# A new order for the drain of an attention and expert kernel: shifts and value products first, spare banks, other groups

### Which function is being tuned?

```python
# 16 sequences of 128 tokens, width 128, 16 heads of 8, 8 experts of hidden width 512
x = x + tanh(g_xattn) * (softmax(q k^T / sqrt(8)) v @ wo.T + bo)     # q from layernorm(x); k, v from ctx
xf = layernorm(x).reshape(2048, 128)
top1 = argmax(xf @ gate_w.T + gate_b, axis=-1)                       # one expert per token
y = for each token: relu(xf @ w1[top1].T + b1[top1]) @ w2[top1].T + b2[top1]
x = x + tanh(g_ffn) * y
```

### What does the change do?

- The groups of batches are 4, 4, 3, 2 and 3 instead of 4, 4, 4, 2 and 2. The third group's choice and rank come directly after the last round.
- Both halves of the last batch's shifted scores, and then the value products of batches 14 and 15, come before the residuals of batches 13 to 15. The value products of batch 15 go to bankA[0], the ranks of groups 2 to 4 and the counts to bankA[1], and x2 and its transpose of the last batches to the banks of the shifted scores and to bankU. The normalised attention has three buffers.
- The transposed residual of the last three batches waits for the attention, not for the eviction of x2. VectorE normalises x2 for batches 8 to 15. GpSimd's scatters of groups 1 to 4 all stand behind its last normalisation.
- Padding: SyncE 4, ScalarE 3, and GpSimd 1 as an indirect scatter. SyncE waits for the table of block rows only, which takes one step fewer.

The core of the diff:

```diff
-GROUPS = [(0, 4), (4, 8), (8, 12), (12, 14), (14, 16)]
-LOOP_GROUPS = 3
-SEED_ROUND, CHOOSE_ROUND, RANK_ROUND, PLACE_ROUND = 7, 9, 9, 10
+GROUPS = [(0, 4), (4, 8), (8, 11), (11, 13), (13, 16)]
+NEWTON_GROUPS = 3
+SEED_ROUND, CHOOSE_ROUND, RANK_ROUND, PLACE_ROUND = 4, 6, 6, 7
 COPIED_RANKS = 2
...
-        def rank_cols(k):
-            return slice(2 * T, 2 * T + NE * len(bats(k)))
+        def rank_place(k):
+            at = 2 * T if k < COPIED_RANKS else (k - COPIED_RANKS) * CB * NE
+            return bankU if k < COPIED_RANKS else bankA[1], slice(at, at + NE * len(bats(k)))
+        count_at = bankA[1][:, 3 * CB * NE:3 * CB * NE + NE]
+        def x2_place(b):
+            return bankX[:, 128:256] if b < NB - 2 else bankC_[2 * b - 2 * NB + 5][:, 0:D]
+        def x2T_bank(b):
+            return bankX if b < NB - 3 else [bankC_[0], bankC_[2], bankU][b - NB + 3]
+        def group_at(i, step_round):
+            ks = [k for k in range(len(GROUPS)) if i < NB and i == GROUPS[k][1] - 1 + step_round]
...
-            sp.wait_ge(block_rows, 2)
+            sp.wait_ge(block_rows, 1)
...
-                    sp.wait_ge(padded, 16 * 6)
-                    sp.wait_ge(padded_pool, 16 * 2)
+                    sp.wait_ge(padded, 16 * (NE - 1))
+                    sp.wait_ge(padded_pool, 16)
                     sp.wait_ge(scattered, 16 * NB)
...
             def scatter(k, first=0, last=CB):
                 pool.wait_ge(slot_done, k + 1)
                 for b in bats(k)[first:last]:
-                    if k < LOOP_GROUPS:
+                    if k < COPIED_RANKS:
                         pool.wait_ge(xn2_pool, b + 1)
-                    elif k == LOOP_GROUPS:
-                        pool.wait_ge(xn2_act, b - GROUPS[k][0] + 1)
                     else:
-                        pool.wait_ge(xn2_dve, b - GROUPS[k][0] + 1)
+                        pool.wait_ge(xn2_dve, b - GROUPS[COPIED_RANKS][0] + 1)
...
             for b in range(OWN_NORM):
                 normalise(b)
-                k, part = b // CB - 1, b % CB
-                if k < 0:
-                    continue
-                if part == 0:
-                    invert_std(k)
-                elif part == 1:
-                    logits(k)
-                    norm2(bats(k)[0:2])
-                    if k:
-                        scatter(k - 1, 2, 4)
-                elif part == 2:
-                    norm2(bats(k)[2:4])
-                else:
-                    scatter(k, 0, 2)
+                if b in (4, 8, 11):
+                    invert_std([4, 8, 11].index(b))
+                if b in (5, 9, 12):
+                    logits([5, 9, 12].index(b))
+                if b in (5, 6, 9, 10):
+                    norm2((b - 5, b - 4) if b % CB == 1 else (b - 4, b - 3))
+                if b in (7, 9):
+                    scatter(0, b - 7, b - 5)
                 if b == 6:
                     pool.wait_ge(ld_b2, 16)
                     pool.tensor_scalar(experts[:, :, W_B2:WCOPY], experts[:, :, W_B2:WCOPY],
                                        tg[:, 1:2], 0.0, ALU.mult, ALU.add).then_inc(b2g_done, 1)
-            logits(2)
-            scatter(1, 2, 4)
-            norm2(bats(2))
-            scatter(2)
-            scatter(LOOP_GROUPS)
-            pad_regions(pool, mybir.EngineType.Pool, 6, NE, padded_pool)
-            scatter(LOOP_GROUPS + 1)
+            for k in range(1, len(GROUPS)):
+                scatter(k)
...
+            pool.indirect_dma_start(sorted_dram, bass.IndirectOffsetOnAxis(ap=pad_idx[:, 0:1], axis=0), fill[:], None,
+                                    bounds_check=NROWS - 1, oob_is_err=False).then_inc(padded_pool, 16)
...
+            ev_mT(NB - 1)
+            exps(NB - 2, 1)
+            ev_x2(NB - 4)
+            exps(NB - 1, 0)
+            ev_x2T(NB - 4)
             exps(NB - 1, 1)
-            ev_x2(NB - 3)
-            ev_x2T(NB - 3)
-            ev_raw(NB - 3)
+            ev_sums(NB - 2)
+            ev_raw(NB - 4)
             def std_x2(k):
                 act.wait_ge(agg2, GROUPS[k][1])
                 act.activation(std2[:, cols(k)], mv2[:, cols(k), 1], ACT.Sqrt, bias=eps_col[:]).then_inc(std2_done, 1)
-            std_x2(LOOP_GROUPS)
-            ev_x2(NB - 2)
-            ev_x2T(NB - 2)
+            std_x2(NEWTON_GROUPS)
+            for b in (NB - 3, NB - 2):
+                ev_x2T(b)
+                ev_x2(b)
+            ev_raw(NB - 3)
+            ev_x2T(NB - 1)
+            ev_x2(NB - 1)
             ev_raw(NB - 2)
-            act.wait_ge(nmr2_done, 1)
-            for b in bats(LOOP_GROUPS):
-                act.activation(token_row[:, b, 0:D], token_row[:, b, D:2 * D], ACT.Identity,
-                               bias=nmr2[:, b:b + 1], scale=rstd2[:, b:b + 1]).then_inc(xn2_act, 1)
-            ev_x2(NB - 1)
-            ev_x2T(NB - 1)
             ev_raw(NB - 1)
-            std_x2(LOOP_GROUPS + 1)
-            pad_regions(act, mybir.EngineType.Activation, 4, 6, padded)
+            std_x2(NEWTON_GROUPS + 1)
+            pad_regions(act, mybir.EngineType.Activation, 4, NE - 1, padded)
...
-            def own_norm2(k):
-                s = cols(k)
-                dve.scalar_tensor_tensor(nmr2[:, s], mv2[:, s, 0], -1.0, rstd2[:, s], ALU.mult, ALU.mult).then_inc(nmr2_done, 1)
+            def norm2(*batches):
+                for b in batches:
+                    dve.tensor_scalar(token_row[:, b, 0:D], token_row[:, b, D:2 * D], mv2[:, b, 0:1], rstd2[:, b:b + 1],
+                                      ALU.subtract, ALU.mult).then_inc(xn2_dve, 1)
...
-            finish_attention(NB - 3)
+            choose(2)
+            invert(NB - 3)
+            normalise(NB - 3)
+            place(2)
             x2_stats(NB - 4)
-            choose(2)
-            finish_attention(NB - 2, 2)
-            x2_stats(NB - 3)
+            norm2(*bats(2))
+            for b in (NB - 2, NB - 1):
+                invert(b)
+                normalise(b)
             own_logits(3)
             choose(3)
-            own_norm2(3)
-            finish_attention(NB - 1)
+            x2_stats(NB - 3)
+            x2_stats(NB - 2)
+            norm2(*bats(3))
+            x2_stats(NB - 1)
             place(3)
-            x2_stats(NB - 2)
-            x2_stats(NB - 1)
             own_logits(4)
             choose(4)
-            for b in bats(4):
-                dve.tensor_scalar(token_row[:, b, 0:D], token_row[:, b, D:2 * D], mv2[:, b, 0:1], rstd2[:, b:b + 1],
-                                  ALU.subtract, ALU.mult).then_inc(xn2_dve, 1)
+            norm2(NB - 3)
             dve.wait_ge(count_mm, 1)
             dve.wait_ge(rank_mm, 5)
-            dve.tensor_tensor(steer[:, NBLK:NBLK + NE], bankU[:, 0:NE], cf[:, C_REG:C_REG + NE], ALU.add).then_inc(pad_rows, 1)
+            dve.tensor_tensor(steer[:, NBLK:NBLK + NE], count_at, cf[:, C_REG:C_REG + NE], ALU.add).then_inc(pad_rows, 1)
             place(4)
+            norm2(NB - 2, NB - 1)
+            dve.scalar_tensor_tensor(pad_idx[:], count_at[:, NE - 1:NE], float((NE - 1) * REGION), cf[:, C_TOK:C_TOK + 1],
+                                     ALU.add, ALU.add).then_inc(pad_idx_done, 1)
...
-            step(dve.tensor_tensor(bgone, ble, nblk[:].unsqueeze(1).to_broadcast([128, NBLK, NE]), ALU.mult))
+            step(dve.tensor_tensor(bgone, ble, coef[:].unsqueeze(1).to_broadcast([128, NBLK, NE]), ALU.mult))
+            step(dve.tensor_reduce(rowsum[:], bgone, axis=AX.X, op=ALU.add))
+            step(dve.tensor_tensor(browf[:], rowsum[:], cf[:, C_B128:C_B128 + NBLK], ALU.add))
+            dve.tensor_scalar(steer[:, 0:NBLK], browf[:], float(SPARE), None, ALU.min).then_inc(block_rows, 1)
...
-            step(dve.tensor_reduce(bgonef[:], bgone, axis=AX.X, op=ALU.add))
-            step(dve.scalar_tensor_tensor(bwithin[:], bgonef[:], -128.0, cf[:, C_B128:C_B128 + NBLK], ALU.mult, ALU.add))
-            step(dve.scalar_tensor_tensor(browf[:], bexpf[:], float(REGION), bwithin[:], ALU.mult, ALU.add))
-            dve.tensor_scalar(steer[:, 0:NBLK], browf[:], float(SPARE), None, ALU.min).then_inc(block_rows, 1)
...
-                    elif b <= OWN_NORM:
+                    elif b < NB - 1:
                         pe.wait_ge(sums_ev, b)
                     else:
-                        pe.wait_ge(attn_done, b)
+                        pe.wait_ge(max_done, 2 * NB)
                     pe.wait_ge(one_init, 1 + NG)
                 pe.wait_ge(exp_done, 2 * b + n + 1)
+                bank = bankU if b < NB - 1 else bankA[0]
                 for i in (2 * n, 2 * n + 1):
...
             def residual(b):
                 pe.wait_ge(attn_done, b + 1)
-                pe.wait_ge(mT_ev, min(NB, b + 4))
                 if b == 0:
                     pe.wait_ge(wo_g_done, 1)
                     pe.wait_ge(gate_c_done, 1)
+                elif b < NB - 2:
+                    pe.wait_ge(raw_ev, b)
+                if b < NB - 2:
```

(160 more changed lines are left out.)

11 lines of the change are left out of this document (8 added, 3 removed).

### What did one profiled run look like?

The page is one execution under the profiler, slowest core; times in us unless marked ns, Lnnn a source line. Parts: engine busy times, 40 slices in busy tenths (PEclk is TensorE's granted clock), DMA queues, the critical chain, the costliest instruction groups (busy, mean ns, idle before and its releaser), DMA issues.

```text
span 188.1 us, 6597 instructions
## 1 busy us (share of the span) xinstructions
PE 156.8 (83%) x2505; PEld 123.6 (66%) x2505; DVE 105.2 (56%) x265; ACT 84.6 (45%) x201; POOL 90.9 (48%) x164
## 2 busy tenths in 40 slices
PE   7789869959799999999998799880799698899940
PEld 2255547637588878888786676550388698898930
DVE  0996857837478787879884415471034254534420
ACT  3269657636366656665665152300134343533400
POOL 8949800000004761688156882415007376767660
PEclk9999999999999999999999657997569999999995
DMA  3985555899100000101010111017574958677210
GB/s 124 275 312 191 197 194 197 263 360 374 57 5 3 3 3 3 60 4 60 4 61 2 63 57 58 32 57 261 198 254 163 316 185 259 223 209 261 99 42 14
DMA packets 17840, 25.89 MB, mean 138 GB/s; under 512 B 2367, under 2 KB 11201, under 8 KB 17809
## 3 DMA queue, kind: packets, MB, share of 16 engines
q1 hardware_dynamic: 16016, 21.71, 34.7%
q0 software_dynamic: 1504, 3.49, 5.2%
q10 hardware_dynamic: 288, 0.27, 0.4%
HBM read 10.23 MB, written 4.69 MB: 79 GB/s over the span
## 4 chain that ended last, share of the span: by engine, by line
PE 51%; SPq 13%; issue 10%; DMA 7%; DVE 7%; POOL 5%; ACT 3%; POOLq 1%; ACTq 0%; DVEq 0%
PE bankU L1094 16%; PE bankA L1010 5%; SPq L265 5%; SPq L343 4%; PE bankX L1117 4%; SPq L335 3%; DMA qk_st<-sorted_rows 3%; PE bankX L1122 3%; PE bankX L1127 3%; POOL out L498 2%; PE bankC L978 2%; DMA x_sb<-in_x 2%; PE bankC L1015 2%; PE bankC L988 2%; PE bankC L1020 2%
## 5 line engine op out<-in xcount | busy, mean ns | idle before, releaser
L747 DVE TENSOR_REDUCE mcol<-bankA 128x8 f16<-128x1024 f32 x32 | 39.1, 1221 | 19.1 <-PE bankA L1010 19.1
L589 ACT ACTIVATE prob<-bankC 128x1024 f32<-128x1024 f32 x32 | 32.7, 1021 | 5.8 <-PE bankC L1020 5.8
L1094 PE MATMUL bankU<-prob,v_sb 128*32 128x128 f32 x512 | 27.9, 290 | 1.9 <-issue 1.5
L1094 PE MATMUL bankU<-prob,one_sb 128*32 128x128 f32 x512 | 27.5, 286 | 2.2 <-issue 2.2
L920 DVE TENSOR_SCALAR qk_st<-bankC,qk_st 128x128 f32<-128x128 f32 x40 | 12.2, 346 | 24.6 <-PE bankC L1232 24.6
L455 POOL TENSOR_TENSOR attnT<-sums,rden 128x128 f32<-128x128 f32 x13 | 6.1, 466 | 37.1 <-DVE rden L758 36.9
L447 POOL DMA_INDIRECT sorted_rows<-token_row,slot x16 | 16.3, 1021 | 15.3 <-DVE slot L835 11.3
L498 POOL DMA_INDIRECT out<-qk_st x20 | 19.8, 990 | 6.5 <-issue 6.5
L1232 PE MATMUL bankC<-qk_st 128*128 128x128 f32 x160 | 22.8, 289 | 0.0
L1232 PEld LDWEIGHTS bankC<-qk_st 128*128 128x128 f32 x160 | 20.8, 203 | 0.2
L669 ACT ACTIVATE qk_st<-bankA 128x128 f32<-128x128 f32 x20 | 5.5, 277 | 34.1 <-PE bankA L1220 34.1
(11 more groups left out here) (135 smaller groups left out, 301.5 us busy)
## 6 DMA issues: line engine op xcount, KB each, us to landing
qk_st<-experts SPq DMA_DIRECT2D x20, 322.0 KB, 3.2
qk_st<-sorted_rows SPq DMA_DIRECT2D x20, 132.0 KB, 2.5
experts<-in_wexp SPq DMA_DIRECT2D x8, 258.0 KB, 5.2
qk_st<-k_part SPq DMA_DIRECT2D x16, 128.0 KB, 2.5
qk_st<-q_part SPq DMA_DIRECT2D x16, 128.0 KB, 2.1
experts<-in_wexp SPq DMA_DIRECT2D x8, 256.0 KB, 5.5
x_sb<-in_x SPq DMA_DIRECT2D x4, 256.0 KB, 6.1
ctx_sb<-in_ctxT SPq DMA_DIRECT2D x4, 256.0 KB, 6.4
```

Of the source, the lines that this page charges most:

```text
L589: act.activation(prob[:, b % 2, s], bankC[:, s], ACT.Exp, scale=SCALE).then_inc(exp_done, 1)
L747: dve.tensor_reduce(mcol[:, b % 2, 2 * SLOT * n:2 * SLOT * (n + 1)].rearrange("p (i w) -> p i w", i=2)[:, :, 0:NG], bankA2[:].rearrange("p ...
L1094: ins = pe.matmul(bankU[SLOT * g:SLOT * g + SLOT, at:at + T], v_sb[:, b, g, i, :] if weights is None else weights, prob[:, b % 2, s], star ...
```

### How long did it take before?

| what | before |
|---|---|
| time, median of 3 runs | 188.9 us (186.54 to 191.26) |
| the profiled execution's own time | 189.89 us |
| its span in the profile | 188.1 us |
| TensorE busy (matmul) | 156.8 us, 83% |
| VectorE busy | 105.2 us, 56% |
| ScalarE busy | 84.6 us, 45% |
| GpSimd busy | 90.9 us, 48% |
| DMA moved | 25.89 MB |
| chain that ended last | PE 51%, SyncE's queue 13%, issue 10%, DMA 7%, VectorE 7%, GpSimd 5% |

### What happened to the run time?

Faster: a run takes 4.2% less time than it did.

| what | after |
|---|---|
| time, median of 4 runs | 180.18 us (180.02 to 182.77), kernel before beside it 188.82 us |
| ratio after to before | 0.9578, 95% interval 0.947 to 0.9687 |
| profiled execution's own time / span | 180.25 us / 178.5 us |

The kernel is faster.

A forecast was written before the change was run, and what follows sets the result against it. The prediction took the drain to set the end, with VectorE its limit after the change. The last one-hot 8 us earlier and a tail 0.7 us shorter gave 8.7, kept as 8, from 188.9: 181.0 us, range 177.5 to 185.5.

The forecast's parts named there:

- the sum forecast: Drain: last one-hot 8 us earlier plus a tail 0.7 us shorter, 8.7 us off 188.9, of which 8 were kept.
- The two terms: Drain: last one-hot at about 115 us instead of 123, 8 us earlier; one-hot to last landing 8.7 us, 0.7 less.
- TensorE's lower clock: Old drain: TensorE is granted 0.73 of its clock; stated without a saving of its own.
- The drain sets the end, through the scatters: After the last scores: expert blocks cannot load until every token row is scattered, so only the drain sets the end.
- Value products of batch 15 at about 104 to 106 us: Drain, TensorE: these products, put straight behind batch 15's shifts, run at about 104 to 106 us; before, at 111.78.
- The transposed residual without the wait for x2's eviction: Drain: no wait for x2's eviction removes one ACT step of 0.28 us and its handshake from each batch.
- VectorE is then the limit, nearly 11 us from the third group's place to the last one-hot: Drain: VectorE's work from about 104.5 us takes nearly 11 us, putting the last one-hot at about 115 us.
- The tail from the one-hot to the landing 0.7 us shorter: Drain's end: slots, three scatters and the pad scatter land 8.7 us after the last one-hot, instead of 9.4.
- The block stage keeps its length: After the last landing: the block stage, led by SyncE's issue queue, should keep its length.
- The time before as the base: Whole kernel: the saving is taken from 188.9 us for the kernel before.

The follow-up runs named there:

- second comparison: The kernel after, unchanged, run again beside the kernel before (median 186.8 us): 181.03 us, ratio 0.9773 (0.9672 to 0.9874).

### Why was the prediction right, and where its steps were not?

It forecast 181.0 us; 180.18 was measured, and 181.03 in a second comparison. The main cause is the new order of the drain, in which VectorE hardly waits any more. From the end of the last row maximum to the last scatter's landing it takes 25.5 us (25.8 in a second trace) instead of 34.2 us in the trace before, 8.7 us less, exactly the sum forecast. That it is exact is in part luck. The two terms missed in opposite directions: counted from the last row maximum the last one-hot came 8.4 us earlier instead of 8, and the tail behind it was 0.3 us shorter instead of 0.7. And two causes are in that sum, of which the prediction mentioned the second, TensorE's lower clock, without a price of its own. With dummy matmuls in the old drain that kept TensorE's clock full, and nothing else changed, the same stretch took 30.4 us. So 4.6 to 4.9 us are the new drain: from the third group's rank to the last one-hot VectorE stood idle for 6.95 of 14.5 us in the old order at full clock, and for 0.92 of 9.6 us in the new. The other 3.8 us go with a half clock that the recorded execution of the old kernel happened to have (0.3 of them are a shorter last transfer). The dummy matmuls did not change the old kernel's time (185.45 against 185.36 us), so the 3.8 us do not show in its typical time. Side by side in the second comparison the gain was 2.3% (interval 1.3 to 3.3%), less than the 4.2% of the first. Of the 4.6 to 4.9 us, the place of the last value products is worth 1.1 and the earlier transposed residual 0.7 in single traces; how the rest divides among the other parts of the change is open.

- **The drain sets the end, through the scatters.** Right: in both traces the blocks' first load follows the last landing within 0.3 us.
- **Value products of batch 15 at about 104 to 106 us.** They ran from 102.2 to about 104.2, and the row maxima had ended 2.6 us earlier than in the old trace, so counted from these they came 0.8 us later than placed. With them put back behind the residuals and the gate of batch 13, the drain's last transfer started 1.1 us later. What their place buys is mainly this: ScalarE's table load for the square root (1.28 us) runs beside them, and with them late it stands in front of an eviction that TensorE waits for. The prediction didn't see that.
- **The transposed residual without the wait for x2's eviction.** Too small to be seen in the time: with that wait and the eviction's old place restored alone the last one-hot came 0.7 us later, and the time moved by 0.2 us (181.21 against 181.03).
- **VectorE is then the limit, nearly 11 us from the third group's place to the last one-hot.** Right in the mechanism: it is busy 8.68 us of 9.6 there, against 7.55 of 14.5 in the old drain at full clock. The term was mis-sized by 1.4 us: it ran from 102.4 to 111.95 us, 9.6 us instead of nearly 11. That the last one-hot stood there and not at 115 is for the greater part (2.6 us) the earlier end of the row maxima.
- **The tail from the one-hot to the landing 0.7 us shorter.** Not so: counted from the one-hot's start it is 9.33 and 9.66 us in two traces of the kernel after, 9.60 before. The term left out the 0.8 us from the slots (113.3 us) to the first of the four transfers (114.11). The other split of the padding and the shorter row table were not run by themselves; the tail leaves them no gain to show.
- **The block stage keeps its length.** In the two traces it grew from 55.7 to 57.4 us behind the last landing. But with the same block stage the other kernels had 55.5 to 57.8, so no cause in the change is shown. Keeping TensorE busy over the handover, which halved the low-clock stretch there, gave 180.01 us, no gain that can be told.
- **The time before as the base.** The prediction took 188.9 us, the median of three executions, as it stood, and here it had luck. The old kernel's medians beside the later runs were 185.36 and 186.8 us; 8 us less than these would have been 177.4 and 178.8, not the 181.03 measured beside the second. The recorded execution of the old kernel had lost time upstream too, in rounds 5 and 6, where VectorE waited 3.4 and 2.6 us for scores. Its last row maximum ended 2.6 us later than in the kernel after. TensorE had stood still for 2.22 and 1.51 us ahead of these scores; for what, the trace doesn't name.

New groups by themselves, in the old order, gave no gain (188.71 us against 185.36): the third group's rank no longer waited, but then TensorE waited for an eviction behind the table load, and the clock fell to 0.57. As ScalarE's steps had to be placed anew for it, what the groups add inside the change stays open.

On the clock the Trainium skill, "TensorE: Matmul & The Clock Gate", Part 1, says that it is gated by how busy the engine has been recently. The traces agree in this place: it fell to half at 105.3 us (0.50 of full, the lower of its two levels, 1.2 GHz) after TensorE had idled from 103.2 to 104.5, and with those 1.3 us filled it stayed at 1.00. An idle stretch of 2.22 us from 39.4 us on, in the same trace, left it at 1.00. On the table load the Trainium skill, "ScalarE: Activation LUTs", section "What ACT_TABLE_LOAD costs", states some 1,283 ns for the load and 1,380 ns more of drain. The traces agree on the first (1.28 us) and show no such drain here: in the old kernel the load began 0.01 us after the step ahead of it, and the square root followed 0.02 us after the load.

### What carries over to other kernels?

In a drain, put the long independent work (here the last value products, worth 1.1 us) where another engine has a fixed cost to pay (here a table load), and let one engine, VectorE, run without a gap; then count that engine's work to get the end. Before one trace is taken as the base of a sum, cut it at events that the change can't move: here 3.8 us that went with a half clock, and at least some of a delay of 2.6 us ahead of the drain, belonged to the recorded execution, not to the kernel. Moving one part of such an order by itself (the groups) can bring nothing, as the next wait takes its place.

### What did the hardware show that was not expected?

In the old kernel TensorE idle for 1.3 us, after some 50 us of nearly full work, was followed by 10 us of half clock (105.3 to 115.5 us), during which it was busy almost throughout. But such an idle stretch is not followed by the half clock every time: in the same trace TensorE stood still for 2.22 us from 39.4 us on and for 1.51 us from 46.8 on, and the clock stayed at 1.00. And the same wait of 1.66 us near 26 us was followed by half clock in the kernel after (0.73 from 27 to 31 us) and by full clock in the kernel before. So what an idle stretch costs is read from more than one trace. In the kernel after the clock fell at 117.6 us, 2.4 us after the last dummy matmul ended at 115.24, and came back at 131.2, 10.5 us after TensorE resumed at 120.77. With the gap there filled, it still fell, at about 124.6 us, as the blocks began.
